# Self-attention keys and values from the latent: 64 weight rows against 128 with zeros

**Profiler page.** How to read it: one execution, slowest core, us unless ns; L and a number is a source line. 1 busy time by engine, 2 the same in 40 slices (tenths; PEclk the granted TensorE clock), 3 DMA queues, 4 the chain that set the end, 5 groups by cost and what they waited for, 6 DMA issues and landing times.

```text
span 772.3 us, 10339 instructions
## 1 busy us (share of the span) xinstructions
PE 740.2 (96%) x3512; PEld 337.3 (44%) x3512; DVE 506.3 (66%) x743; ACT 416.7 (54%) x800; POOL 218.1 (28%) x327
## 2 busy tenths in 40 slices
PE   8799999999999999999999999999999999999995
PEld 5442343243233233233423332333544756468884
DVE  5499848956978878887797789771566222532554
ACT  4356868777767776875775867666211121222111
POOL 5242133214305414313321420010104631400444
PEclk9899999999999999999999999999999999999998
DMA  8518433316214514512331232005102564000011
GB/s 263 180 42 264 107 109 125 81 34 202 70 42 150 152 42 113 155 49 77 121 91 42 97 110 67 18 2 163 56 1 93 188 203 156 19 1 0 31 39 42
DMA packets 51891, 73.31 MB, mean 95 GB/s; under 512 B 7808, under 2 KB 42880, under 8 KB 51840
## 3 DMA queue, kind: packets, MB, share of 16 engines
q1 hardware_dynamic: 47248, 63.80, 28.3%
q0 software_dynamic: 2816, 8.46, 2.9%
q10 hardware_dynamic: 1776, 0.40, 0.3%
HBM read 45.04 MB, written 27.33 MB: 94 GB/s over the span
## 4 chain that ended last, share of the span: by engine, by line
PE 75%; DVE 13%; ACT 5%; issue 3%; DMA 2%; SPq 0%; POOL 0%; POOLq 0%; DVEq 0%; ACTq 0%
PE ps L1540 35%; PE ps L1699 12%; PE ps L1735 11%; PE ps L1671 10%; DVE negm L1187 8%; ACT hS L931 3%; PE ps L1535 2%; DVE bst L1065 2%; PE ps L1599 1%; PE ps L1685 1%; DMA rows<-in_L_xattn_wq_dram 1%; DMA scrq<-mix 1%; PE ps L1630 1%; PE ps L1594 1%; DMA w<-scrq 0%
## 5 line engine op out<-in xcount | busy, mean ns | idle before, releaser
L1187 DVE TENSOR_REDUCE negm<-ps 128x2 f32<-128x1024 f32 x256 | 303.5, 1220 | 75.8 <-PE ps L1671 68.0
L931 ACT ACTIVATE hS<-ps 128x512 f32<-128x512 f32 x512 | 280.7, 604 | 113.7 <-PE ps L1735 111.7
L1735 PE MATMUL ps<-w 98*128 98x512 bf16 x512 | 169.3, 383 | 5.4 <-DVE qk L1120 1.9
L1671 PE MATMUL ps<-w 96*128 96x512 bf16 x512 | 154.0, 382 | 9.4 <-DVE negm L1187 4.9
L1699 PE MATMUL ps<-hS,mix 128*17 128x512 f32 x1024 | 134.7, 598 | 0.2
L1735 PEld LDWEIGHTS ps<-w 98*128 98x128 bf16 x512 | 43.7, 96 | 156.3 <-ACT hS L931 96.3
L1671 PEld LDWEIGHTS ps<-w 96*128 96x128 bf16 x512 | 47.4, 98 | 62.3 <-DVE negm L1187 12.8
L1388 DVE SCALAR_TENSOR_TENSOR ctxs<-qk,ps 128x512 f32<-128x512 f32 x32 | 22.0, 688 | 72.9 <-ACT qk L967 45.9
L967 ACT ACTIVATE qk<-ps 128x512 f32<-128x512 f32 x32 | 19.1, 597 | 76.1 <-PE ps L1540 73.3
L1540 PE MATMUL ps<-w,hS 128*128 x256 | 55.6, 379 | 0.0
L1540 PEld LDWEIGHTS ps<-w,hS 128*128 128x128 f32 x256 | 48.6, 190 | 7.0 <-issue 0.5
(11 more groups left out here) (218 smaller groups left out, 876.4 us busy)
## 6 DMA issues: line engine op xcount, KB each, us to landing
w<-scrq SPq DMA_DIRECT2D x32, 384.0 KB, 4.3
scrk<-mix SPq DMA_DIRECT2D x24, 256.0 KB, 2.3
scrq<-mix SPq DMA_DIRECT2D x16, 384.0 KB, 3.4
w<-scrk SPq DMA_DIRECT2D x32, 192.0 KB, 2.9
scrq<-mix SPq DMA_DIRECT2D x24, 256.0 KB, 2.6
w<-scrk SPq DMA_DIRECT2D x32, 128.0 KB, 3.0
w<-in_L_ffn_W_experts_dram SPq DMA_DIRECT2D x8, 512.0 KB, 8.1
mix<-scrf SPq DMA_DIRECT2D x4, 528.0 KB, 3.8
```

What stands on the lines that cost most here:

```text
L931: nc.scalar.activation(prob[:, kt % PROB_SLOTS, s % HG, :], slot_bank(("unit", u)), ACT.Exp, scale=SC).then_inc(s_exp, 1)
L1187: V.tensor_reduce(negm[:, gi % 2, h, 2 * t2:2 * t2 + 2], ps[:, bank:bank + 2, :], AX.X, ALU.max, negate=True).then_inc(s_re, 1)
L1671: last = MM(ps[:, bank + t, :], qs[0:STK, g, h, tt * P:(tt + 1) * P], ks[0:STK, g, h, :], start=True, stop=True)
L1735: MM(o, ks[:, g, h, kt * P:(kt + 1) * P], qs[:, g, h, :], start=True, stop=True).then_inc(s_sT, 1)
```

**Old kernel.**

| | before |
|---|---|
| median of 3 runs | 771.09 us |
| span of the profiled execution | 772.3 us |
| TensorE matmul busy | 740.2 us (96%) |
| TensorE weight load busy | 337.3 us (44%) |
| VectorE busy | 506.3 us (66%) |
| ScalarE busy | 416.7 us (54%) |
| GpSimd busy | 218.1 us (28%) |
| matmuls L1594, 16 records | 9.0 us |
| matmuls L1599, 32 records | 9.0 us |

**Reference program.**

```python
q = (src @ Wq).reshape(Bb, Tt, H, DH).transpose(0, 2, 1, 3)
k = (src @ Wk_c @ Wk).reshape(Bb, Tt, H, DH).transpose(0, 2, 1, 3)   # Wk_c: 256 x 64, Wk: 64 x 256
v = (src @ Wv_c @ Wv).reshape(Bb, Tt, H, DH).transpose(0, 2, 1, 3)   # Wv_c: 256 x 64, Wv: 64 x 256
q = _apply_rope(q, sin, cos)
k = _apply_rope(k, sin, cos)
```

**Patch.** The weights out of the latent move into two slots of 256 columns. Slot 0 has the key weights on rows 0 to 63 and zeros below, slot 1 the value weights on rows 64 to 127 and zeros above. The matmuls then read all 128 partitions of the latent. VectorE writes the zeros with two memsets at the start, and the counts of the semaphore `s_ini` grow by two.

```diff
-        fkv = sb("fkv", [P, D], F32)
+        fkv = sb("fkv", [P, 2, D], F32)
...
-                (fkv[DC:2 * DC, :], f_wv),
+                (fkv[DC:2 * DC, 1, :], f_wv),
...
+            V.memset(fkv[DC:P, 0, :], 0.0).then_inc(s_ini, 1)
+            V.memset(fkv[0:DC, 1, :], 0.0).then_inc(s_ini, 1)
...
-... + [(fkv[0:DC, :], hT[0:DC, 1, 0:D])]:
+... + [(fkv[0:DC, 0, :], hT[0:DC, 1, 0:D])]:
...
-                    last = MM(o, fkv[0:DC, f * P:(f + 1) * P], cT[0:DC, 0, :], start=True, stop=True)
+                    last = MM(o, fkv[:, 0, f * P:(f + 1) * P], cT[:, 0, :], start=True, stop=True)
...
-                        last = MM(o[:, j * D:(j + 1) * D], cT[DC:2 * DC, 0, tt * P:(tt + 1) * P], fkv[DC:2 * DC, :],
+                        last = MM(o[:, j * D:(j + 1) * D], cT[:, 0, tt * P:(tt + 1) * P], fkv[:, 1, :],
                                   start=True, stop=True)
```

More of the change, by code:

```diff
@@ L1053, in setup @@
                 V.tensor_scalar(n2_bc[:], n2_bc[:], tg[:, 1:2], None, ALU.mult).then_inc(s_ini, 1)
-                for w_, raw in [(fq[:, c_, :], hT[:, 0, c_ * D:(c_ + 1) * D]) for c_ in range(CT)] + [(fkv[0:DC, :], hT[0:DC, 1, 0:D])]:
+                for w_, raw in [(fq[:, c_, :], hT[:, 0, c_ * D:(c_ + 1) * D]) for c_ in range(CT)] + [(fkv[0:DC, 0, :], hT[0:DC, 1, 0:D])]:
                     for f in range(2):
@@ L1057, in setup @@
                                       raw.rearrange("p (h j f) -> p f j h", f=2, j=DH // 2)[:, f]).then_inc(s_ini, 1)
-                dve.wait_ge(s_ini, 5 + EPG + 1 + 6)
+                dve.wait_ge(s_ini, 7 + EPG + 1 + 6)
                 dve.sem_inc(s_set, 1)
@@ L1191, in row_max @@
                     if gi == 0:
-                        dve.wait_ge(s_ini, 5 + EPG)
+                        dve.wait_ge(s_ini, 7 + EPG)
                     m = negm[:, gi % 2].rearrange("p h t -> p (h t)")
@@ L1721, in _ @@
             pe.wait_ge(s_one, 2)
-            pe.wait_ge(s_ini, 5 + EPG)
+            pe.wait_ge(s_ini, 7 + EPG)
             for n in range(NI):
```

**After the run.** Run time stayed within half a per cent, down by 0.28%.

| | before | after |
|---|---|---|
| median | 771.24 us (22 runs, 769.78 to 773.7) | 769.09 us (22 runs, 767.25 to 772.23) |
| ratio to before | | 0.9972, 95% interval 0.9964 to 0.9981 |
| span of the profiled execution | 772.3 us | 766.6 us |
| TensorE matmul busy | 740.2 us | 735.5 us |
| VectorE busy | 506.3 us | 506.8 us |

The kernel became faster by 0.28%, about 2.2 us, and the interval of the ratio puts the gain between 1.5 and 2.8 us. The two profiled executions lie 5.7 us apart, so more than half of what separates them is not the gain. In every timed run the span is 1.7 to 1.8 us shorter than the device time, so the profiled execution of before stands for about 774.0 us (an estimate), above all of its 22 timed runs, and that of after took 768.3.

The account below looks back on a forecast made before the run. It took TensorE, busy 96% of the span, to bound the four self-attention instances. 8 x 0.19 + 8 x 0.11 = 2.4 us at most, 60% counted, about 1.4 us, memsets hidden: 769.8 us, range 767.6 to 772.0.

Parts of the forecast that it names:

- the three outcomes named: Whole kernel: faster by over 0.3% (chance 0.19), within 0.3% (0.72), slower by over 0.3% (0.09).
- The excess is weight loads that do not hide when the row shape changes: Self-attention key and value visits: time beyond full records read as exposed weight loads; full rows remove 2.4 us at most.
- A key visit has 0.19 us to give: Self-attention key tiles: a visit of two records took 1.05 us, against 0.86 for two full records of 512 columns.
- A value visit has 0.11 us to give: Self-attention value tiles: a visit of four records took 1.06 us, against 0.95 for four full records of 256 columns.
- The full visit of comparison: Chain of waits: eight full records of 256 columns took 1.89 us, so four were taken as 0.95.
- Eight and eight visits, of which 60% count, 1.4 us: Self-attention: of 2.4 us at most over 8 key and 8 value visits, 60% counted, about 1.4 us.
- The two memsets are hidden: Start, VectorE: two 64x256 memsets cost at most 0.48 us together, hidden by 2.36 us idle for the load of x.
- The way to slower: Self-attention: 64-row loads already hide behind other-row matmuls, full ones cannot; 16 visits, 0.19 us more each, 774.1 us; slower: 0.09.

**Why the prediction was right, and which step missed.**

The prediction said 769.8 us, with a range of 767.6 to 772.0, most likely within 0.3%. Measured were 769.09 us and a ratio of 0.9972 (0.9964 to 0.9981). The direction and the range held, and within 0.3% was the likeliest of the three outcomes named; the gain was 2.2 us where 1.3 were forecast from the 771.1 us then known (the prediction's own sum gave 1.4, which would be 769.7).

**The main cause.** The gain comes from the weight loads around the 64-row matmuls, which did not start ahead of time. With the new layout and both memsets but matmuls of 64 rows the kernel took 770.91 us, ratio 0.9995 (before took 771.36 in that session). With the keys alone on 128 rows it took 769.9, with the values alone 770.28, and the change, with both, 769.09. A self instance visits the key tiles twice and the value tiles twice, and a visit is all the records of one tile. On the chain of waits each self instance is 0.48 us shorter: 0.19 in the second key visit (1.05 to 0.86), 0.10 in the score matmul behind it (0.32 to 0.22), and 0.20 in the first value visit (1.06 to 0.86). Four instances make 1.9 us, inside the 1.5 to 2.8 us that the interval of the ratio allows.

How the loads behave is seen in the timeline of TensorE (PEld are its weight loads; start us, us, line, operation) at the second key visit, first before, then after:

```profile
235.27 0.39 PE L1735 MATMUL ps<-w 98*128 98x512 bf16 x1 [0.49 <-DVE qk L1120]
235.59 0.29 PEld L1594 LDWEIGHTS ps<-cT,fkv 64*128 64x128 f32 x2 [0.23 <-issue]
235.59 1.12 PE L1594 MATMUL ps<-cT,fkv 64*128 64x512 f32 x2
236.64 0.10 PEld L1735 LDWEIGHTS ps<-w 98*128 98x128 bf16 x1 [0.76 <-ACT hS L931]
236.64 0.39 PE L1735 MATMUL ps<-w 98*128 98x512 bf16 x1
```

```profile
231.80 0.39 PE L1737 MATMUL ps<-w 98*128 98x512 bf16 x1 [0.59 <-DVE qk L1122]
231.80 0.42 PEld L1596 LDWEIGHTS ps<-cT,fkv 128*128 128x128 f32 x2
232.03 1.02 PE L1596 MATMUL ps<-cT,fkv 128*128 128x512 f32 x2
232.46 0.10 PEld L1737 LDWEIGHTS ps<-w 98*128 98x128 bf16 x1 [0.24 <-issue]
232.89 0.38 PE L1737 MATMUL ps<-w 98*128 98x512 bf16 x1
```

Before, the load for the 64 rows starts at 235.59, when its matmul does, 0.32 us behind the start of the score matmul. After, it starts at 231.80 together with that score matmul, and the key matmul follows 0.23 us behind it. The same happens on the way out: the load of the next score matmul started only with its matmul (236.64), and now starts 0.43 us ahead of it (232.46 against 232.89). The load itself did not get shorter: 184 ns in the median for 64 rows and 190 for 128. The Trainium skill, page "TensorE: Matmul & The Clock Gate", section "LDWEIGHTS (loading the stationary operand)", says that the time of a load goes by its columns and not by its rows, and this trace agrees, with 184 against 190 ns. The same page of the Trainium skill, section "Why this matters for your kernels", says that a single matmul of 32 rows takes the time of one with 128. For 64 rows the plain records agree (589 and 590 ns), but a visit to such a matmul among fuller ones does not, with 1.05 against 0.86 us; there the measurement decides.

Point by point:

- *The excess is weight loads that do not hide when the row shape changes.* Right, with one limit: of the row counts tried, only 64 has it. With the keys on 96 rows, between score matmuls of 98, the visit took 0.86 us, as with 128.
- *A key visit has 0.19 us to give.* Right for the visit (1.05 to 0.86 us), and too small by the 0.10 us that the score matmul behind it gave as well (0.32 to 0.22). The prediction had looked at the visit alone and not at who paid for its load on the way out.
- *A value visit has 0.11 us to give.* This term was mis-sized: it gave 0.20 us (1.06 to 0.86). The full visit of comparison, eight records in 1.89 us, held about 0.17 us of stall of its own, since eight at the 0.215 us of a value record after the change are 1.72. Half of it was thus taken for the price of a full visit. The way out gave nothing more here: the score matmul behind the visit went from 0.32 to 0.22 us as well, but the one after it went from 0.22 to 0.32, so the two together stayed at 0.54. Its load, in the timeline of after, is put down to ScalarE, whose exponential ended at 236.62:

```profile
236.67 0.10 PEld L1737 LDWEIGHTS ps<-w 98*128 98x128 bf16 x1 [0.43 <-ACT hS L931]
```

- *Eight and eight visits, of which 60% count, 1.4 us.* The share was a guess, and the chain shows what stands in its place. The first key visit of each instance gives 0.09 us of TensorE's time (start to start, 232.69 to 233.74 before, 229.22 to 230.18 after), but TensorE then waits for VectorE's rotation in any case, and that wait grew from 0.49 to 0.59 us. The second value visit stayed at 1.07 to 1.08 us on the chain: it comes, like the first key visit, behind matmuls of 17 columns, and its load started only with its matmul (both at 238.41). From start to start it went from 1.06 to 0.97 us, but there the next step on the chain is ScalarE's emptying of the tile, which the earlier load of the next matmul does not help. Four key and four value visits count, at 0.29 and 0.20 us each, in all 2.0 us by these rounded terms and 1.9 by the stretches. That 1.4 us came near is luck in part: too many visits were multiplied by too small a price.
- *The two memsets are hidden.* Right. They took 0.27 us each, and VectorE still idled 1.68 us (2.36 before) for the load of x. With them and without the full rows the kernel took 770.91 us.
- *The way to slower: full loads no longer hide behind a matmul on the other rows, 774.1 us.* Did not happen: it is the loads of 64 rows that did not hide.

Between the 1.9 us of the chain and the 2.2 us of the ratio lies less than the interval's width; nothing more is needed to explain it. Of the 5.7 us between the two profiled executions, another 3.5 had gone before the first self instance's second key tile. They are no part of the gain: the profile of the new layout with 64-row matmuls had the same point 2.8 us earlier than before (232.47 against 235.27 us), and that kernel took 770.91 us. Why that one execution of before opened so late stays open.

**What to carry to other kernels.**

Where small matmuls stand one by one between larger ones, compare the time from start to start, their own and that of the matmul behind them, with a full one in the same place: a visit of 64-row matmuls cost 0.2 to 0.3 us more on the chain here, and rows of zeros took that away at the price of two memsets that ran in an idle stretch. Multiply by the visits that the chain keeps, after looking at what runs ahead of each and at who waits next. And locate a difference between two profiles before explaining it: of 5.7 us, 3.5 lay ahead of the part of the work that the change makes shorter.

**What the runs showed of the hardware.**

- With 128 weight columns, loads ran ahead from 98 rows to 96 and 128, from 96 to 98 and 128, and from 128 back to 98 (start to start 0.22 us), but not into or out of a 64-row visit, on partitions 0 to 63 (keys) as on 64 to 127 (values): there the load started 0.30 us or more behind the start of the matmul before it. Between the records of one 64-row visit they did run ahead (0.22 us from start to start for the values). A visit started 0.09 us later, had one record 104 ns longer, and the matmul behind it was late by 0.1 us. The page "TensorE: Matmul & The Clock Gate" of the Trainium skill, section "The mechanism", says that a load is pulled ahead when its row group is free or when it goes to the background buffer. Loads of 128 rows that start with a running 98-row matmul fit the second; why a 64-row load is not treated so, no run here shows. Counts between 64 and 96 were not tried.
- Behind the matmuls of 17 weight columns even a full-row load did not run ahead: the second value visit kept 1.08 us with 128 rows, against 0.86 for the first, and a pair of score matmuls behind them took 0.54 us (from 234.69 us), against 0.43 behind those for the row maxima (from 244.29 us). The 17 columns themselves were not varied in any run.
- The granted clock of the opening differed between executions of almost the same work: as means over 33 to 36 us, 0.50 before, 0.70 with the new layout and 64 rows, 0.72 with the keys alone on 128 rows, and 1.00 with the values alone on 128 rows and with the whole change.
